# Second attention: the low half of the turned z behind the maximum of its slot, and the adjacency mask one slot sooner

## What was changed

In VectorE's slot, `hl` moves from the first place to the place right behind the maximum of that slot. The mask, which turns the adjacency into 0 or a large negative number, moves from slot 15 to slot 14 of its graph, that is from slot 7 of a step to slot 6; its place in the text of the slot stays.

```diff
-          ... "store_qk": 13, "mask": 15, "S": 17, "max": 17,
+          ... "store_qk": 13, "mask": 14, "S": 17, "max": 17,
...
             def slot(t, h):
                 if True:
-                    if bf := due(t, h, "hl"):
-                        dve.wait_ge(hh_ready, count(bf, 1, 1))
-                        nc.vector.tensor_tensor(hl[:].rearrange("p c n -> p (c n)"), back_bank[:], hh[:].rearrange("p c n -> p (c n)"),
-                                                ALU.subtract).then_inc(hl_ready, 1)
                     for j, name in enumerate(("q", "k")):
...
                             last = nc.vector.tensor_tensor_reduce(junk[:, s, it], score[s][:, it], mask[:, i, it], -1.0, 3e38,
                                                                   ALU.add, ALU.min, neg_max[:, i, col:col + 1])
                         last.then_inc(max_done, 1)
+                    if bf := due(t, h, "hl"):
+                        dve.wait_ge(hh_ready, count(bf, 1, 1))
+                        nc.vector.tensor_tensor(hl[:].rearrange("p c n -> p (c n)"), back_bank[:], hh[:].rearrange("p c n -> p (c n)"),
+                                                ALU.subtract).then_inc(hl_ready, 1)
                     if bm := due(t, h, "offset"):
```

More of the change, by code:

```diff
@@ L1633, in attention_second @@
     AT = {"load": 4, "load_adj": 4, "xT": 8, "xh": 8, "xl": 9, "q": 10, "q_hi": 10, "q_lo": 11, "linked": 7, "k": 12, "k_hi": 12, "k_lo": 13,
-          "count": 9, "any": 9, "v": 14, "v_out": 14, "zero_q": 12, "far": 10, "store_qk": 13, "mask": 15, "S": 17, "max": 17,
+          "count": 9, "any": 9, "v": 14, "v_out": 14, "zero_q": 12, "far": 10, "store_qk": 13, "mask": 14, "S": 17, "max": 17,
           "offset": 24, "turn_max": 25, "max_rows": 26, "store_m": 26, "ST": 28, "relu": 28, "add": 29, "exp": 29, "halved": 31, "sums0": 37, "sums1": 39, "values": 33, "res": 45,
```

## What the kernel has to compute

```python
def _L1_gnn_ref(features, adj, Wq, Wk, Wv, Wffn, g1, b1, g2, b2):
    q = heads(features @ Wq)                       # 8 heads of 32
    k = heads(features @ Wk)
    v = heads(features @ Wv)
    e = jnp.einsum('whqd,whkd->whqk', q, k)
    e = jnp.where(e >= 0, e, ALPHA * e)
    attn = jax.nn.softmax(jnp.where(adj[:, None] > 0, e, NEG), axis=-1)
    h = jnp.einsum('whqk,whkd->whqd', attn, v)
    h = h.transpose(0, 2, 1, 3).reshape(w, n, H * DH)
    out = _layernorm(h, g1, b1)                    # z before it is turned
    out = jnp.concatenate([out, features], axis=-1) @ Wffn.T
    out = _layernorm(out, g2, b2)
    return out + features
```

## Where the time went without the edit

| what | value |
|---|---|
| median of 3 runs | 3117.26 us (3116.36 to 3118.22) |
| the profiled execution: its own time | 3120.98 us |
| the profiled execution: its span | 3117.4 us |
| TensorE (PE) busy | 3014.1 us, 97% |
| VectorE (DVE) busy | 2487.2 us, 80% |
| ScalarE (ACT) busy | 1998.1 us, 64% |
| GpSimd (POOL) busy | 1673.0 us, 54% |
| granted TensorE clock | 0.99 of full speed |

### Profiler output for the unedited kernel

How to read it: one execution, slowest core, us unless ns; L and a number is a source line. 1 busy time by engine, 2 the same in 40 slices (tenths; PEclk the granted TensorE clock), 3 DMA queues, 4 the chain that set the end, 5 groups by cost and what they waited for, 6 DMA issues and landing times.

```text
span 3117.4 us, 75377 instructions
## 1 busy us (share of the span) xinstructions
PE 3014.1 (97%) x27909; PEld 2052.1 (66%) x27909; DVE 2487.2 (80%) x6763; ACT 1998.1 (64%) x3703; POOL 1673.0 (54%) x1512
## 2 busy tenths in 40 slices
PE   7999999999999989999999999999999999999994
PEld 4666666666666656666666667777777777777773
DVE  5888888888888876666666668888888888888882
ACT  4666665666666555666666657777777777777773
POOL 2555555555555553434344444666666666666664
PEclk9999999999999999999999999999999999999997
DMA  5445444444444432332323234444444444444430
GB/s 165 139 137 154 131 139 132 144 134 140 138 131 141 133 113 80 68 82 75 82 68 82 68 122 131 140 144 141 139 142 143 142 141 137 137 137 137 143 124 30
DMA packets 360385, 382.56 MB, mean 123 GB/s; under 512 B 101312, under 2 KB 268864, under 8 KB 360000
## 3 DMA queue, kind: packets, MB, share of 16 engines
q1 hardware_dynamic: 358848, 376.04, 39.4%
q10 hardware_dynamic: 1152, 1.52, 0.2%
HBM read 242.16 MB, written 118.49 MB: 116 GB/s over the span
## 4 chain that ended last, share of the span: by engine, by line
PE 74%; POOL 8%; DVE 7%; issue 7%; ACT 2%; DMA 1%; SPq 0%; POOLq 0%; DVEq 0%; ACTq 0%
PE bank_down L2300 4%; PE bank_pairs L2179 4%; PE bank_score L1581 4%; PE bank_down L2583 3%; PE bank_down L2585 3%; PE bank_down L2584 3%; PE bank_pairs L2583 3%; PE bank_pairs L2584 3%; PE bank_pairs L2182 3%; PE bank_pairs L2585 3%; PE bank_score L2204 3%; PE bank_pairs L2193 3%; PE bank_proj L2164 3%; PE bank_proj L2166 3%; PE bank_proj L2165 3%
## 5 line engine op out<-in xcount | busy, mean ns | idle before, releaser
L2533 DVE TENSOR_TENSOR f_gl<-f_act,f_gh 128x512 f16<-128x512 f32 x256 | 283.5, 1108 | 227.2 <-ACT f_act L2451 226.9
L1896 ACT ACTIVATE f_gh<-bank_pairs 128x512 f32<-128x512 f32 x512 | 304.2, 594 | 242.4 <-PE bank_pairs L2182 242.2
L2108 DVE CUSTOM_DVE_ANT_0 b_junk<-bank_score,b_mask 128x256 bf16<-128x256 f32 x1024 | 390.4, 419 | 38.9 <-issue 38.2
L1414 DVE TENSOR_TENSOR a_linked<-a_prob,a_mask 128x1024 f32<-128x1024 f32 x256 | 356.8, 1394 | 3.6 <-ACT a_prob L1209 3.6
L2000 POOL TENSOR_TENSOR f_xb<-f_gh 128x512 f32<-128x512 f32 x256 | 335.8, 1312 | 32.8 <-ACT f_gh L1896 32.5
L2446 ACT ACTIVATE f_gh<-bank_pairs,s_f_b 128x512 f16<-128x512 f32 x256 | 175.4, 685 | 247.5 <-PE bank_pairs L2585 247.5
L1984 POOL TENSOR_TENSOR b_nw_root<-b_nw_var,b_minus_halves 128x2 f32<-128x2 f32 x128 | 112.6, 880 | 402.3 <-DVE b_nw_neg_mean L2049 402.3
L1209 ACT ACTIVATE a_prob<-bank_down 128x1024 f32<-128x1024 f32 x256 | 259.4, 1013 | 107.2 <-PE bank_down L1495 102.1
L1407 DVE TENSOR_REDUCE a_neg_max<-bank_pairs 128x4 f32<-128x1024 f32 x256 | 307.3, 1201 | 0.8 <-PE bank_pairs L1508 0.8
L1902 ACT ACTIVATE bank_pairs<-bank_pairs 128x512 f32<-128x512 f32 x512 | 305.5, 597 | 0.0
L2583 PE MATMUL bank_down<-s_w,f_gh 128*128 128x256 f16 x1024 | 279.1, 273 | 0.8 <-DVE f_gl L2533 0.8
(11 more groups left out here) (280 smaller groups left out, 9392.8 us busy)
## 6 DMA issues: line engine op xcount, KB each, us to landing
qk_scratch<-a_qk SPq DMA_DIRECT2D x128, 256.0 KB, 2.2
qk_scratch<-b_qk SPq DMA_DIRECT2D x128, 256.0 KB, 2.3
a_stack_a<-qk_scratch SPq DMA_DIRECT2D x192, 128.0 KB, 2.7
a_stack_b<-qk_scratch SPq DMA_DIRECT2D x192, 128.0 KB, 2.7
first_rows<-qk_scratch SPq DMA_DIRECT2D x192, 128.0 KB, 2.7
f_gl<-qk_scratch SPq DMA_DIRECT2D x192, 128.0 KB, 2.7
a_x_sb<-x_t SPq DMA_DIRECT2D x64, 256.0 KB, 2.8
a_adj_sb<-adj_t SPq DMA_DIRECT2D x64, 256.0 KB, 2.9
```

The lines of the kernel that those rows point to most:

```text
L1414: nc.vector.tensor_tensor(linked[:, k], prob[:, k], mask[:, be[1] % 2].unsqueeze(1).to_broadcast([P, 2, NT * N]), ALU.mult).then_inc(link_ ...
L1896: nc.scalar.activation(prob[:, he], score_t[s].rearrange("p t n -> p (t n)"), ACT.Exp, scale=ALPHA).then_inc(exp_done, 1)
L2108: last = nc.vector.tensor_tensor_reduce(junk[:, s, it], score[s][:, it], mask[:, i, it], -1.0, 3e38, ALU.add, ALU.min, neg_max[:, i, col:c ...
L2533: nc.vector.tensor_tensor(gl[:, bu[1] % 2, f], act32[:, f % 2], gh[:, bu[1] % 2, f], ALU.subtract).then_inc(low_done, 1)
```

## Forecast, written ahead of the run

The prediction took TensorE to set the pace in the second attention; 0.55 us of standing a step over 64 graphs made 35 us, so 3117 + 35 = 3152 us, between 3136 and 3166 us.

## Timing with the edit

Change in run time: +1.1%.

| what | before | after |
|---|---|---|
| median of 3 runs | 3117.26 us | 3150.59 us (3149.55 to 3151.18) |
| ratio after to before | | 1.0108, 95% interval 1.0091 to 1.0125 |
| span of the profiled execution | 3117.4 us | 3147.2 us |
| TensorE busy | 3014.1 us, 97% | 2991.9 us, 95% |
| VectorE busy | 2487.2 us, 80% | 2481.3 us, 79% |

The changed kernel is slower by 33.3 us, or 1.1%. Busy times hardly differ, so no engine got more work: time was lost waiting. (TensorE's 22 us less are no saving. The trace of the changed kernel lacks 189 of 27909 matmul records; with the mask alone moved, which took no longer than before, the same number is missing and TensorE reads 2993.8 us.)

A forecast was written before the change was run, and what follows sets the result against it.

The forecast's parts named there:

- Is TensorE the pace, and does VectorE count only through what it hands over?: Second attention: TensorE's matmuls run almost without a gap, VectorE idles 97.1 us; its changes count only through TensorE's waits.
- Does the mask fit into the idle time of slot 6?: VectorE, slot 6: the mask's 1465 ns fit into 1.60 us of idle time, a gain in order, not in time.
- the wait that the profile booked to the low half before: TensorE before out_x: the booked wait was taken for the sums' matmuls draining, the low half having about 0.45 us to spare.
- The forecast's strongest other way: Slot 7 without the mask frees a late VectorE, winning 0.2 us a step, near 3104 us; chance 0.05 for faster by over 0.2%.
- How long does TensorE stand?: Before out_x: low half behind scores and two reductions makes TensorE stand 0.55 us a step, between 0.35 and 0.75 us.
- How often?: Second attention: the 0.55 us stand was counted in each step, over 64 graphs, making 35 us.

## Afterwards

### Why the prediction was right, and where a term was off

**The main cause.** TensorE's `out_x`, the product of the features with the second half of Wffn, is written to the bank that holds the turned z, so it waits until VectorE has read the low half from there. The low half thus stands on the way to `out_x`, and the maximum behind which it was put waits for scores that TensorE makes just before. So TensorE stood idle in almost every step: its matmuls were idle for 31.0 us before `out_x` instead of 1.8 us, and the time rose by 33.3 us, from 3117.26 to 3150.59 us. With the low half moved alone, the kernel lost 32.4 us and TensorE was idle for the same 31.0 us; with the mask moved alone it lost nothing (ratio 1.0001, interval 0.9992 to 1.0011).

**Is TensorE the pace, and does VectorE count only through what it hands over?** Held. With the mask alone moved, VectorE's idle time ahead of the low half fell from 109.3 to 37.9 us and the time did not move.

**Does the mask fit into the idle time of slot 6?** Held. In the changed kernel the mask of one step ends at 2523.45 us, and VectorE still waits 0.97 us for the scores of head 6.

**Was the wait that the profile booked to the low half before, 0.4 us in 58 steps, a real one?** No, as forecast. Only the weight loads were idle there; the matmuls before `out_x` were idle for 1.8 us in all 64 steps, and in the step read the matmuls of the sums, which run just ahead of it, are shown as busy to 2511.46 us, past the start of `out_x` at 2511.40 us:

```profile
2510.85 0.61 PE L2310 MATMUL bank_down<-f_xb,pick 128*32 128x256 f32 x8
...
2511.40 0.10 PEld L2164 LDWEIGHTS bank_back<-wf,b_x_early 128*128 128x128 f16 x1 [0.41 <-DVE b_hl L2055]
```

Such ends are modelled, but the runs bear it out. With the low half between the two reductions it started 0.60 us later behind the scores than before, and `out_x` only 0.21 us later; behind both reductions it was 0.95 and 0.55 us. Both times about 0.4 us of the delay cost nothing. The forecast's strongest other way had taken the wait for a late VectorE that would gain from having less to do. But VectorE was idle before the low half in all 64 steps, until ScalarE's high half came, and relieving slot 7 of the mask left the wait at 26.6 us in 60 steps, the same as before. So that way is closed.

**How long does TensorE stand?** The forecast chained the end of the scores, two reductions of together 0.69 us and 0.69 us for the low half, and came to 0.55 us later in each step. From the scores to `out_x` the traces show 1.31 us before and 1.86 us after, which is 0.55 us. No other wait made up for it: from one `out_x` to the next it took 19.05 to 19.06 us before and 19.60 us after. With the low half put between the two reductions it was 1.52 us from the scores to `out_x`, and the loss fell to 12.2 us: the loss goes with the place of the low half, reduction by reduction.

**How often?** Here a term was off. The forecast multiplied by 64 graphs, but in the last three steps no head 6 is due, the low half has no maximum ahead of it, and nothing is lost: up to their `out_x` these steps took 16.7, 14.9 and 11.8 us both before and after. With 61 steps the same 0.55 us give 33.6 us; measured were 33.3 us, where the forecast had 35 us.

**Why the gain did not come.** The mask's move made VectorE free sooner, and it spent that time in front of the maximum: between 1900 and 3050 us its idle time there rose from 32.3 to 160.5 us. Being early there gave TensorE nothing, since VectorE was waiting for TensorE's own scores.

### What to carry to other kernels

On an engine with time to spare, the order within a slot still decides when the busiest engine gets its operands: put first what that engine waits for and whose inputs are there, and behind it what waits for that engine's newest output. Before moving a piece, follow it both ways: what must now end before it can start, and how much time its reader leaves between its end and its use (here 0.45 us, 0.05 us of it for the hand-over, against a move by about 0.95 us). In a software pipeline count the steps in which the two pieces really meet; at the ends they may not.

### What the runs showed of the hardware

VectorE's two comparisons of the int32 adjacency (`mask` and `linked`, 512 elements a partition) have no one length in these traces; it depends on what GpSimd does. In the kernel with the low half moved alone, GpSimd and VectorE ran so in one step:

```profile
2506.13 1.27 POOL L2024 TENSOR_TENSOR f_z_out<-f_z_out 128x512 f32<-128x512 f32 x1
...
2507.36 1.45 POOL L2000 TENSOR_TENSOR f_xb<-f_gh 128x512 f32<-128x512 f32 x1
...
2506.88 0.80 DVE L2149 TENSOR_SCALAR b_linked<-b_adjt_sb 128x512 f16<-128x512 int32 x1
...
2507.60 1.49 DVE L2155 TENSOR_SCALAR b_mask<-b_adj_sb 128x512 bf16<-128x512 int32 x1
```

`linked` ends at 2507.68 us and the mask at 2509.09 us, each 0.28 us after the end of the GpSimd addition that was running when it started (2507.40 and 2508.81 us). In the changed kernel the mask ends at 2523.45 us, 0.28 us after GpSimd's multiplication (2521.90 to 2523.17 us), and in the kernel with the low half behind `linked`, `linked` ends at 2519.30 us, 0.28 us after the addition that ends at 2519.02 us. Started early in a GpSimd operation such a comparison takes 1.46 us, and 0.52 us before the end of one 0.80 us. In the changed kernel all 117 of them from 1900 to 3050 us end 0.27 to 0.29 us after the GpSimd operation that was running at their start. Where the comparison came first, as in one step of the kernel with the mask moved alone, it took 0.42 us, and GpSimd's addition, which started 0.01 us later, took 1.54 us instead of about 1.27 us:

```profile
2243.65 0.42 DVE L2149 TENSOR_SCALAR b_linked<-b_adjt_sb 128x512 f16<-128x512 int32 x1
2243.66 1.54 POOL L2024 TENSOR_TENSOR f_z_out<-f_z_out 128x512 f32<-128x512 f32 x1
```

So the 0.60 us for `linked`, read from one step of the kernel before, was no price for it: with the low half behind it, it held VectorE for 1.38 us.

The Trainium skill, page "SBUF — State Buffer", section "Who interferes with whom", says that a VectorE operation in a mode that uses both ports, which a tensor_scalar can enter, and a GpSimd operation exclude each other, and that the one that starts second waits until the first has ended. The trace agrees in both orders: 0.28 us behind GpSimd's end where the comparison came second, and a longer addition where GpSimd came second. That it is the port is not shown: no run took GpSimd's work away.

In the kernel with the low half behind `linked`, TensorE's granted clock read 0.50, its 1.2 GHz level, right behind 14 of the 53 stands of 1.84 to 1.86 us; behind the other 39 it stayed at 1.00. In the stretches from 1900 to 3050 us of the changed kernel, with stands of about 0.5 us, its mean stayed at 1.00. The Trainium skill, page "TensorE: Matmul & The Clock Gate", section "What's actually happening", says that the clock has these two levels and that being idle takes the lower one. The trace agrees on the levels; that idling lowers the clock it bears out only for 14 stands of 53.
